# Idle matmuls on zeros ahead of three early stages of a two-layer kernel on eight cores

## What was changed

A helper `keep_awake` issues matmuls of 128x128 zeros by 128x512 zeros into a bank that is overwritten afterwards. It is called with 11 passes before the transposes of the first piece, with 6 before the first projection of that piece, and with 10 before the first tile of the first FFN unit. Each call stands after the claim of its bank and ahead of the stage's own waits, some of which move behind the claim. VectorE sets the zeros first, and a new semaphore says so. GpSimd's chains count their own instructions on one shared semaphore in place of one each. No other instruction is added or reordered.

```diff
+            def keep_awake(dst, passes):
+                nil = zero[:].bitcast(F16)[:, 0:1]
+                for _ in range(passes):
+                    pe.matmul(dst[:, 0:N], nil.to_broadcast([P, P]), nil.to_broadcast([P, N]), start=True, stop=True)
...
                 for c, h, _, _ in a_pieces(s):
                     dst = claim(("A", h, "T", 0))
+                    if h == 0:
+                        pe.wait_ge(zero_ok, 1)
+                        keep_awake(dst, 11)
                     pe.wait_ge(a_normed[s].sem, a_normed[s].at(c, 1))
...
-                    weights("qkv", c == 0)
-                    pe.wait_ge(aT_lo[s].sem, aT_lo[s].at(c, 1))
                     for g in range(3):
                         dst = claim(("A", h, "qkv", g))
+                        if g == 0:
+                            if h == 0:
+                                keep_awake(dst, 6)
+                            weights("qkv", c == 0)
+                            pe.wait_ge(aT_lo[s].sem, aT_lo[s].at(c, 1))
...
-                    weights("eu" if which else "swi", u == 0)
...
                             if i == 0 and kind == "g":
+                                if f == 0:
+                                    keep_awake(dst, 10)
+                                weights("eu" if which else "swi", u == 0)
...
+            dve.memset(zero[:], 0.0).then_inc(zero_ok, 1)
             dve.memset(ones[:], 1.0)
...
-            dve.memset(zero[:], 0.0)
...
         def _(pool):
+            own = Own(sem, "own_pool")
```

More of the change, by code:

```diff
@@ L387, in two_postnorm_layers @@
         consts_in, ident_in_ok, ident_ok = sem("consts_in"), sem("ident_in_ok"), sem("ident_ok")
+        zero_ok = sem("zero_ok")
         filled_ok, sel_ok = sem("filled_ok"), sem("sel_ok")
@@ L1562, in chain_a @@
             def chain_a(s):
-                own = Own(sem, f"own_pa{s}")
                 tiles, cols = a_cols(s)
@@ L1592, in chain_b @@
             def chain_b(s):
-                own = Own(sem, f"own_pb{s}")
                 pool.wait_ge(filled_ok, 1)
@@ L1607, in chain_t @@
             def chain_t():
-                own = Own(sem, "own_pt")
                 pool.wait_ge(filled_ok, 1)
```

## The computation

```python
# layer 0, attention-like part, x is (2, 2048, 256)
qkv = _rms(x) @ w_qkv.T
q, k, v = jnp.split(qkv, 3, axis=-1)
q, k = _rms(q), _rms(k)
w = jnp.exp(k)
y = sigmoid(q) * (cumsum(w * v, axis=1) / (cumsum(w, axis=1) + 1e-06))
u, g = jnp.split(y @ w_swiglu.T, 2, axis=-1)
x = layernorm(x + (x + u * silu(g) @ w_out.T))
# layer 0, FFN: base projection + shared LoRA + top-2 of 6 routed LoRAs, layernorm
# layer 1, attention-like part: in/gate projections, conv of 4 taps, per-channel scan, out projection, layernorm
# layer 1, FFN: top-2 of 8 experts (swiglu) + a shared expert, layernorm
```

## The kernel as it stood

| what | value |
|---|---|
| time, median of 3 runs | 385.16 us |
| the profiled execution's own time | 383.54 us |
| span of its slowest core | 381.5 us (cores 375.9 to 381.5) |
| mean granted TensorE clock of the cores | 0.971 to 0.977 |
| TensorE matmuls (PE) busy | 330.3 us, 87% |
| VectorE (DVE) busy | 300.7 us, 79% |
| ScalarE (ACT) busy | 278.2 us, 73% |
| GpSimd (POOL) busy | 118.2 us, 31% |
| chain that ended last | PE 39%, ACT 20%, DVE 16%, DMA 9%, issue 8% |

### Its profile

One profiled execution on the slowest core, in us unless ns is written; L12 is line 12 of the kernel. 1 busy time (PEld: TensorE's weight loads), 2 busy tenths in 40 slices (PEclk: granted clock), 3 DMA queues, 4 the chain that ended last, 5 costly groups with the idle time before them and its releaser, 6 DMA issues.

```text
span 381.5 us, 6973 instructions; the slowest of 8 cores (375.9 to 381.5 us)
## 1 busy us (share of the span) xinstructions
PE 330.3 (87%) x2448; PEld 230.7 (60%) x2448; DVE 300.7 (79%) x802; ACT 278.2 (73%) x526; POOL 118.2 (31%) x160
## 2 busy tenths in 40 slices
PE   1784987989989999999999987957877999999984
PEld 0573866778576557556785764625746656567762
DVE  2689778886779976967699999987886987887643
ACT  4689887896789888667468859837863989965451
POOL 2003333614412346442411333221343031225233
PEclk9996999999999999999999999969998999999999
DMA  6990096400110015020043003003002010000100
GB/s 165 329 294 19 9 274 231 156 17 0 24 36 2 0 35 159 2 57 2 0 61 80 2 0 58 0 1 47 10 2 56 3 22 7 1 2 0 34 12 14
DMA packets 24426, 21.15 MB, mean 55 GB/s; under 512 B 17816, under 2 KB 22680, under 8 KB 23880
## 3 DMA queue, kind: packets, MB, share of 16 engines
q1 hardware_dynamic: 24392, 20.72, 20.5%
HBM read 15.99 MB, written 0.52 MB: 43 GB/s over the span
## 4 chain that ended last, share of the span: by engine, by line
PE 39%; ACT 20%; DVE 16%; DMA 9%; issue 8%; POOL 4%; SPq 3%; POOLq 0%; ACTq 0%; DVEq 0%
PE bank L682 12%; PE bank L684 10%; PE bank L683 10%; ACT L939 5%; DVE X L1429 4%; DMA mine_y<-in_wpack_dram 4%; POOL hTl L1588 3%; DMA X<-in_wpack_dram 2%; ACT hTh L1040 2%; DVE sg L1382 2%; PE bank L739 2%; DVE bn L1201 2%; DMA xa<-in_x_dram 2%; DMA xTl<-X 2%; SPq L645 2%
## 5 line engine op out<-in xcount | busy, mean ns | idle before, releaser
L1588 POOL TENSOR_TENSOR hTl<-sg,hTh 128x256 f16<-128x256 f32 (+5 forms) x76 | 63.1, 832 | 169.7 <-ACT hTh L1040 169.4
L682 PE MATMUL bank<-yTh,Wh 128*128 128x256 f16 (+1 forms) x192 | 60.6, 316 | 7.3 <-POOL yTl L1579 5.8
L939 ACT ACT_TABLE_LOAD x50 | 64.2, 1283 | 3.7 <-DVE prob L1246 1.5
L683 PE MATMUL bank<-yTl,Wh 128*128 128x256 f16 (+1 forms) x192 | 60.4, 314 | 0.0
L684 PE MATMUL bank<-yTh,Wl 128*128 128x256 f16 (+1 forms) x192 | 60.3, 314 | 0.0
L682 PE MATMUL bank<-Wh,hTh 128*128 128x256 f16 (+1 forms) x184 | 50.8, 276 | 6.9 <-POOL hTl L1588 6.2
L1031 ACT ACTIVATE sg<-bank 128x256 f32<-128x256 f32 (+5 forms) x76 | 32.2, 427 | 26.1 <-PE bank L684 13.7
L683 PE MATMUL bank<-Wl,hTh 128*128 128x256 f16 (+1 forms) x184 | 50.4, 274 | 0.0
L684 PE MATMUL bank<-Wh,hTl 128*128 128x256 f16 (+1 forms) x184 | 50.4, 274 | 0.0
L1382 DVE SCALAR_TENSOR_TENSOR sg<-bank,sg 128x256 f32<-128x256 f32 (+5 forms) x76 | 35.3, 472 | 16.3 <-ACT sg L1031 8.3
L1429 DVE SCALAR_TENSOR_TENSOR X<-pj,sm,X 128x256 f32<-128x256 f32 (+1 forms) x72 | 43.5, 617 | 2.5 <-ACT X L1099 1.5
(11 more groups left out here) (178 smaller groups left out, 815.6 us busy)
## 6 DMA issues: line engine op xcount, KB each, us to landing
xa<-in_x_dram SPq DMA_DIRECT2D x8, 256.0 KB, 6.1
drive<-in_wpack_dram SPq DMA_DIRECT2D x2, 1024.0 KB, 7.8
mine_y<-in_wpack_dram SPq DMA_DIRECT2D x1, 1024.0 KB, 10.6
pj<-in_wpack_dram SPq DMA_DIRECT2D x1, 1024.0 KB, 9.9
tok<-in_x_dram SPq DMA_DIRECT2D x4, 256.0 KB, 5.4
tok<-in_x_dram SPq DMA_DIRECT2D x2, 512.0 KB, 6.4
X<-in_wpack_dram SPq DMA_DIRECT2D x1, 1014.0 KB, 12.2
pj<-in_wpack_dram SPq DMA_DIRECT2D x1, 896.0 KB, 5.0
```

Source lines behind the costliest of these rows:

```text
L682: pe.matmul(dst, lhs[0], rhs[0], start=first, stop=False, skip_group_check=True)
L683: pe.matmul(dst, lhs[0], rhs[1], start=False, stop=False, skip_group_check=True)
L939: act.preload_act_table_set(functions)
L1588: pool.tensor_tensor(hTl[0:m, n % HR, 0:cols], sg_of(which, u, i)[0][0:m], hTh[0:m, n % HR, 0:cols], ALU.subtract).then_inc(h_lo, 1)
```

## Expected

TensorE at 1.2 GHz after pauses was taken to cost 2.7 us at the first projection and 2.3 at the FFN tile. Gains of 0 to 1 and 0.7 to 2.3 us sum to 0.7 to 3.3, likeliest 2.4: 382.7 us (379.5 to 386.0).

## Timing with the edit

The edit saved 0.55% of the run time.

The changed kernel takes 382.9 us (median of 22 runs) against 384.41 us for the kernel before: ratio 0.9945, 95% interval 0.9926 to 0.9963. Five of the changed kernel's 22 runs, in which one die was disturbed, took 400 to 408 us and are in that median but in none of the ratios; without them the median is 382.48 us. The profiled execution took 381.89 us.

A forecast was written before the change was run, and what follows sets the result against it.

The forecast's parts named there:

- within 1 per cent of before: Whole kernel: the changed time lies within 1% of the time before; chance 0.67, against 0.25 faster and 0.08 slower.
- the larger term of the sum: First FFN tile: of the 2.3 us by which the tile runs faster, 0.7 to 2.3 us comes through past VectorE.
- The early passes: First projection: starts 2 to 3 us late, at 14.8 to 16 us, then 0.11 us a matmul; net gain 0 to 1 us.
- The ten passes at the first FFN tile: First FFN tile: ten passes take 2.1 us of TensorE's 5.78 us idle time and delay nothing; the clock probably stays up.
- the clock probably stays up, and the tile runs 2.3 us faster: First FFN tile: after ten passes TensorE probably keeps its raised clock, saving 2.3 us on the tile.
- get past VectorE: After the first FFN tile: VectorE had waited only 0.69 us for it, so 0.7 to 2.3 us comes through.
- chained work carries this to the end: Rest of the kernel: chained work should carry the summed gain, 0.7 to 3.3 us, to the end.
- Nothing later is touched: Code after the first FFN tile: the change touches nothing there, and the sum has no term for it.

## Looking back

### Why the time was foretold well and its parts were not

The forecast was 382.7 us (379.5 to 386.0), within 1 per cent of before as the likeliest case, and 382.9 us was measured. The time came out; two of the steps to it did not. So the number owes much to luck: the larger term of the sum, 0.7 to 2.3 us from the first FFN tile, measured nothing, and what added instructions do to the code behind them, which the sum put at nothing, seems to have filled its place (0.2 to 0.4 per cent, below).

**The early passes: right in kind.** The forecast was that the 11 passes, which stand between the two groups of transposes, delay the second group and the first projection by 2 to 3 us, that the projection then runs at 2.4 GHz from its start, and that 0 to 1 us remains. The projection's first matmul starts at 13.3 to 15.4 us over the cores, against 12.8 to 13.6 before, which is 1.6 us later on average (14.74 against 13.12) and 2.5 us on the slowest core; all its matmuls then start 0.11 us apart, and its 36th and last starts at 18.56 us on average, against 19.05: 0.5 us gained. With the passes moved into TensorE's idle time before the first transposes of all (13 there, 6 and 6 in the later pauses) the work is hardly delayed, the last matmul starts at 17.3 us on average (one core of eight lost the clock on the way and is in that mean with 19.2), and the kernel takes 380.27 us, 1.0 per cent below before. With the same 25 passes one column wide, which leave the clock down, the ratio is 0.9963. So the gain of a clock that is up is real and reaches the end; in the change as made most of it is spent on passes that the work has to wait for.

**The ten passes at the first FFN tile: wrong.** The step was "the clock probably stays up, and the tile runs 2.3 us faster", of which 0.7 to 2.3 us should get past VectorE, the next link. The clock fell all the same on seven of eight cores, after TensorE had been idle for another 3.6 us behind the passes; with 24 passes and 0.53 us of idleness it stayed up on all eight. Without these ten the kernel took 381.81 us, ratio 0.9946, the same as the change. The Trainium skill, "TensorE: Matmul & The Clock Gate", Part 1: The HAM clock gate, says that activity is watched without regard to where a kernel starts, so that the same kernel turns at different matmuls from run to run; the traces fit that, though between cores: with identical code, one core of eight kept its clock. And a clock kept up is worth little in the end: with the 24 passes the ratio was 0.9949. The forecast that 0.7 to 2.3 us get past VectorE, which had waited only 0.69 us for the tile, was borne out: the stretch from the tile's first matmul to a ScalarE table load near 51 us took 17.12 us with 24 passes and 18.19 with none, 1.1 us less. What failed was the next step, that chained work carries this to the end: over the runs 0.6 us of it is left on the mean core and 0.2 us on the slowest.

**"Nothing later is touched": wrong.** Added TensorE instructions move the moments at which the core loads instructions. On core 0 the load that comes at 106.4 us with no passes comes at 98.3 us with ten one-column passes at the FFN tile, and at 95.7 us with 17 at the start. Each such load is a DMA packet of 0.02 MB. When it falls among the DMA transposes that TensorE waits for, one transpose lands late, on one core after 3.9 us in place of 2.5, and TensorE's wait there grows from 1.1 to 2.5 us. With ten passes at the FFN tile alone this happens twice, near 102 us on five or six cores and near 138 us on all eight. It costs 1.4 us with full passes and 1.7 us with one-column ones, and makes the second kernel slower than before (1.0027). The kernel before has that collision on one of its slowest cores, near 105 us; after the change no core has it. That the change gained by losing it is not shown: the kernel with no passes has it on no core either, and its ratio is 0.9999. Passes of a single column show the effect of added instructions while the first projection still starts at 1.2 GHz: 17 of them at the start give 0.9961 (0.9935 to 0.9987), 17 in the idle time before the FFN tile 0.9978 (0.9966 to 0.9991), 10 in that same place 1.0027 (1.0013 to 1.0041). The Trainium skill, "Runtime: NRT & Kernel Launch", Instruction fetch mechanics, says that instructions are refilled in blocks of 16 KiB by the engine's own DMA queue and that this is "mostly hidden"; the traces agree on the size, and here the block costs up to 1.4 us of TensorE's waiting on one core where it meets a transfer on the path.

**The main cause, then.** The change is 0.55 per cent faster because of its 17 early passes; all else in it measures as zero (0.9999 with no passes, 0.9946 with the early ones alone). Those 17 can act in two ways. As mere instructions they give 0.2 to 0.4 per cent (ratios 0.9978 and 0.9961 with 17 one-column passes, at the FFN tile and at the start). As work that raises the clock they would give the remainder, 0.15 to 0.3 per cent or about 0.6 to 1.2 us, of which 0.5 us is seen at the end of the first projection. The intervals overlap (0.9926 to 0.9966 with full passes, 0.9935 to 0.9987 with one-column ones in the same places), so the split is an estimate. The first part is shown by the 17 one-column passes at the FFN tile; the second is shown for the 25 well-placed passes, where full width takes the ratio from 0.9963 to 0.9898, and is only argued for the change itself. Why 17 one-column passes gain is open. The transposes near 105 us do not explain it: on seven cores of the kernel before the load came behind them and cost nothing, and from about 77 to 144 us the kernels with no passes and with 17 take the same time (33.82 and 32.18 us against 33.82 and 32.19 for the two halves).

**Later collisions.** In every kernel with 17 or more added passes a load of instructions also falls at 226 to 231 us, among another pair of transposes. The first of that pair lands after 4.4 to 5.3 us on the cores after the change, against 3.3 to 3.8 before. The next pair, near 258 us, lands earlier after the change, in 2.4 and 2.5 us on average against 3.9 and 3.4 before. A cost of either is not shown: the stretch between two ScalarE table loads, from about 223 to 230 us, takes 6.56 us after the change and 6.33 with no passes (means of eight cores), but 6.18 with the 25 well-placed passes, which have the same late transposes, and 6.65 with ten full passes at the FFN tile alone, where the load comes later, at 232 to 237 us.

### What to carry to other kernels

Put idle matmuls only where the engine would be idle anyway and ahead of the work, not between two pieces of it, and make them reach to the next real matmul: ten that left 3.6 us of idleness held the clock on one core of eight, and 24 that left half a microsecond held it on all. Test any change that adds instructions against the same instructions with next to no work, since on this kernel that control alone moved the time between 0.996 and 1.003. And where all cores run the same program, look at the spread: in the profiles the slowest core gained 1.7 us while the mean core gained 0.4 us.

### What the runs showed of the hardware that I had not expected

A load of instructions delays a DMA transpose that is under way by 0.6 to 2.5 us, although the packet is only 0.02 MB. Of the first eight transposes of every core in all eleven traces, 704 in all, 29 took over 3 us in place of 2.4 to 2.8, and every one of the 29 had such a load start less than 2 us after its issue or just before it. A pass of one column costs about 0.04 us of TensorE (11 in 0.48 us). And a lead can shrink long after it was won: core 5 after the change kept its clock at the FFN tile, reached a table load of ScalarE at 49.6 us when core 2 reached it at 52.0, and ended only 0.9 us ahead of it. Where its lead went is not shown.
